# A two-layer perceiver block on one core: copies, row work and projections of the latent cross-attention in another order

### What does this kernel compute?

```python
# fourth: the latents attend to the context, 8 heads of 64
xn = layer_norm(x, gamma_x, beta_x)          # the context, 1024 rows a batch
ln = layer_norm(latents, gamma_l, beta_l)
q = (ln @ Wq).reshape(b, m, h, d)
k_x = rope_rotate_k(xn @ Wk); v_x = xn @ Wv  # halves of Wkv; k_l, v_l the same from ln, no rope
sim = jnp.einsum('bhid,bhjd->bhij', q * scale, concat(k_x, k_l))
attn = jax.nn.softmax(sim, axis=-1)
out = jnp.einsum('bhij,bhjd->bhid', attn, concat(v_x, v_l)) @ Wo
# fifth: attention among 64 latents of a batch, 16 heads of 64
attn = jax.nn.softmax(Q @ K / 8, axis=2)
x = X + gelu(attn @ V, approximate=False) @ Wpost
```

### What does the change do?

On ScalarE, the gelu of the fifth sublayer (`averages5`, at `n == 0`) and the copies of its keys (`keys5`, at `n == 4`) come before the step's exponentials instead of after them. On VectorE, what stood between the copies of the transposes and the next peak (normalizing and scaling context rows, the latents' first moments, the fifth sublayer's normalized rows and residual, in tiles 0 and 1 the rest of the third sublayer) comes before the copies; the residual of `outputs4` moves from the end of step 1 to behind the peak of step 2. On TensorE, `values4` comes before the next scores instead of after them. No instruction is added or taken away.

```diff
@@ scalar_program, the loop over t and n
             if t < T - 1 and n == 1:
                 latents4_deviation(t + 1, 2)
+            if t >= 2 and n == 0:
+                averages5(t - 2)
+            if t and n == 4:
+                keys5(t - 1)
             exponentials4(q)
             if n % 4 == 2 and b + 1 < B:
                 context_columns(b + 1)
 
             if t == 1 and n == 1:
                 squares(T - 1, TP[0])
-            if t >= 2 and n == 0:
-                averages5(t - 2)
...
-            if t and n == 4:
-                keys5(t - 1)
             if t and n == 5:
                 exponentials5(t - 1)
@@ vector_program, the loop over t and n
             peak4(q)
+            if t and n == 2:
+                outputs4(t - 1)
             if t < T - 1 and n == 0:
                 moments4(t + 1, k.x[:, t + 1, :])
...
             if t and n == 5:
                 weights5(t - 1)
-            transposed4(q)
 
             if t < T - 1 and n == 0:
                 latents4_first(t + 1)
...
             if t and n == 2:
                 rows_normed5(t - 1)
                 residual5(t - 1)
+            if t == 0 and n == 7:
+                rows_normed(k.xs3[:, :], T - 1, 2)
+
+            transposed4(q)
             if q >= 3 and n % 2 == 1:
                 values4(q // 2 - 1)
-            if t and n == 1:
-                outputs4(t - 1)
-            if t == 0 and n == 7:
-                rows_normed(k.xs3[:, :], T - 1, 2)
@@ tensor_program, the loop over t and n
             transposed4(q)
+            if q >= 3 and n % 2 == 1:
+                values4(q // 2 - 1)
             if q + 1 < 8 * T:
                 scores4(q + 1)
-            if q >= 3 and n % 2 == 1:
-                values4(q // 2 - 1)
             if t and n == 1:
                 outputs4(t - 1)
```

### What did one profiled run look like?

The page is one execution under the profiler, slowest core; times in us unless marked ns, Lnnn a source line. Parts: engine busy times, 40 slices in busy tenths (PEclk is TensorE's granted clock), DMA queues, the critical chain, the costliest instruction groups (busy, mean ns, idle before and its releaser), DMA issues.

```text
span 2300.4 us, 38097 instructions
## 1 busy us (share of the span) xinstructions
PE 2143.7 (93%) x15104; PEld 1796.9 (78%) x15104; DVE 1536.9 (67%) x3214; ACT 859.9 (37%) x1704; POOL 603.4 (26%) x508
## 2 busy tenths in 40 slices
PE   6999999999999999999979899999999989989899
PEld 5988988888888888988856667676776767667778
DVE  6877667676676776767667766666776676657442
ACT  2334343443433434335432434333433434334220
POOL 5334123342223431322232322222222112120000
PEclk8999999999999999999989999999999999999999
DMA  6110101101011001011232222213121211221243
GB/s 220 38 38 20 37 20 37 38 20 37 19 38 37 31 26 32 25 38 40 83 92 74 56 74 58 72 56 92 56 92 56 81 57 47 74 74 37 69 144 128
DMA packets 95792, 135.88 MB, mean 59 GB/s; under 512 B 7361, under 2 KB 81025, under 8 KB 95617
## 3 DMA queue, kind: packets, MB, share of 16 engines
q1 hardware_dynamic: 95040, 132.91, 18.9%
q10 hardware_dynamic: 576, 0.54, 0.1%
HBM read 132.26 MB, written 1.18 MB: 58 GB/s over the span
## 4 chain that ended last, share of the span: by engine, by line
PE 77%; DVE 15%; ACT 4%; issue 3%; ACTq 0%; DVEq 0%
PE bank L1811 14%; PE bank L1838 14%; PE bank L2139 11%; PE bank L1821 5%; PE bank L2082 4%; PE bank L2100 3%; PE bank L1784 2%; PE bank L2118 2%; DVE few L1370 2%; DVE ctx_buf L1183 2%; PE bank L2181 2%; PE bank L2166 1%; PE bank L1850 1%; PE bank L1857 1%; PE bank L2443 1%
## 5 line engine op out<-in xcount | busy, mean ns | idle before, releaser
L589 ACT ACTIVATE probT_high<-bank 128x512 fp32r<-128x512 f32 x256 | 139.2, 596 | 452.5 <-PE bank L1821 452.5
L1838 PE MATMUL bank<-probT_high,ctx_high 128*128 128x256 f32 x1024 | 296.1, 289 | 1.7 <-DVE probT_low L982 1.6
L1838 PE MATMUL bank<-probT_high,ctx_low 128*128 128x256 f32 x1024 | 288.5, 282 | 0.0
L1838 PE MATMUL bank<-probT_low,ctx_high 128*128 128x256 f32 x1024 | 288.5, 282 | 0.0
L2139 PE MATMUL bank<-probT,ctx_buf 128*128 128x256 f32 x1024 | 248.9, 399 | 32.4 <-ACT sm L784 21.6
L2139 PEld LDWEIGHTS bank<-probT,ctx_buf 128*128 128x128 f32 x1024 | 202.8, 201 | 71.0 <-ACT sm L784 24.1
L447 POOL TENSOR_TENSOR ctx_high<-ctx_raw,ones 128x512 fp32r<-128x512 f32 x64 | 72.7, 1136 | 705.9 <-DVE stats_c L900 705.9
L514 POOL TENSOR_TENSOR ctxT_low<-xn,ctxT_high 128x512 fp32r<-128x512 f32 x64 | 80.2, 1283 | 541.7 <-ACT ctxT_high L690 541.7
L1811 PE MATMUL bank<-ctxT_high,qp_high 128*128 128x512 f32 x512 | 213.8, 418 | 5.2 <-DVE qp_low L928 5.2
L715 ACT ACTIVATE prob<-bank,few 128x512 f32<-128x512 f32 x128 | 86.8, 683 | 335.8 <-DVE few L1378 335.8
L962 DVE TENSOR_REDUCE mx<-bank 128x1 f32<-128x1024 f32 x128 | 156.3, 1221 | 76.7 <-PE bank L1811 76.4
(11 more groups left out here) (335 smaller groups left out, 4473.9 us busy)
## 6 DMA issues: line engine op xcount, KB each, us to landing
ctxT_raw<-in_ctx_T SPq DMA_DIRECT2D x16, 1024.0 KB, 5.1
ctx_raw<-in_ctx SPq DMA_DIRECT2D x16, 1024.0 KB, 5.7
xn<-in_ctx_T SPq DMA_DIRECT2D x16, 1024.0 KB, 5.2
big<-stats_rows SPq DMA_DIRECT2D x64, 256.0 KB, 5.8
ctx_buf<-in_ctx SPq DMA_DIRECT2D x16, 1024.0 KB, 5.5
big<-in_L_attn_Wq SPq DMA_DIRECT2D x8, 1024.0 KB, 5.1
big<-in_L_ffn_W SPq DMA_DIRECT2D x8, 1024.0 KB, 7.8
big<-in_L_attn_Wpost SPq DMA_DIRECT2D x7, 1024.0 KB, 5.4
```

What stands on the lines that cost most here:

```text
L589: act.activation(k.probT1[0][:, hf * 4:(hf + 1) * 4, pr * P:(pr + 1) * P], TP[hf].rearrange("p (c q) -> p c q", c=4), ACT.Copy).then_inc(k ...
L1838: m = pe.matmul(U[:, kk * 2 * P:(kk + 1) * 2 * P], k.ctx_hl[b][a][:, c, kk * P:(kk + 1) * P], k.probT1[p][:, c, :], start=c == 0 and a + p ...
```

### How fast was the old version?

| | before |
|---|---|
| median of 3 runs | 2299.91 us (2294.4 to 2300.7) |
| profiled execution, its own time | 2301.7 us |
| profiled execution, span | 2300.4 us |
| TensorE matmul busy | 2143.7 us (93%) |
| VectorE busy | 1536.9 us (67%) |
| ScalarE busy | 859.9 us (37%) |
| GpSimd busy | 603.4 us (26%) |
| TensorE busy, 600 to 900 us (first sublayer) | 294.51 of 300 us |
| TensorE busy, 1360 to 1460 us (fourth sublayer) | 92.06 of 100 us |
| TensorE busy, 1760 to 1860 us (fourth sublayer) | 88.53 of 100 us |
| VectorE busy, 1760 to 1860 us | 64.14 of 100 us |
| ScalarE busy, 1760 to 1860 us | 36.56 of 100 us |

### What did the forecast say?

The prediction took TensorE to bound the fourth sublayer's 64 steps, busy about nine tenths of the time. Waits of 46.9 us removed, less 14 us of stalls, gave 33 us net, so 2267 us, range 2248 to 2286.

### Did it help?

The changed kernel takes 2224.03 us (median of 4 runs, 2221.53 to 2228.78) against 2300.3 us (4 runs, 2294.4 to 2304.3) before.

A forecast was written before the change was run, and what follows sets the result against it.

The forecast's parts named there:

- The waits for gelu and key copies: Fourth sublayer: TensorE's waits of 21.6 us for the gelu and 20.2 us for the key copies nearly all go, 41.8 us.
- The wait for the values' addition: Fourth sublayer: with values ahead of scores, VectorE finishes them while TensorE makes the scores, so 5.1 us go.
- VectorE's row work ahead of the copies: Fourth sublayer: most row work fits in VectorE's idle time; stalls where it does not fit cost 14 us in all.
- Step 5: Fourth sublayer, step already filled by other work: 1 us of stall per tile, 7 us over 7 tiles.
- step 2: Fourth sublayer, where the copies now also wait for ScalarE's square root: 0.5 us each, 3 us in all.
- the two places in the first two tiles: Tiles 0 and 1: third-sublayer work waits for ScalarE's root ahead of the copies, 2 us each, 4 us.
- Net 33 us: Whole kernel: 46.9 us of removed TensorE waits less 14 us of stalls gives 33 us, so 2267 us.
- The strongest way to the other side: All 16 batches: context-row scaling stands in full before the copies; 67 us of cost against 46.9, about 2320 us.

### Why was the prediction right about the direction and wrong about the size?

The main cause, shown: TensorE no longer waits for the gelu (21.6 us before) and for the copies of the fifth sublayer's keys (21.4 us), and its clock no longer falls to 1.2 GHz behind these waits, which is worth some 26 us more. Moving the gelu and the key copies ahead of the exponentials, and nothing else, took the kernel from 2300.3 to 2232.8 us, most of the way to 2224.0. Twelve useless matmuls in each of these waits, with the old order kept, took it to 2273.5 us (ratio 0.989): the waits stayed as long, the useless work came on top, and the other matmuls took some 32 us less.

- *The waits for gelu and key copies, 41.8 us, go.* Right. Neither is left in the trace after.
- *The wait for the values' addition, 5.1 us in the fourth sublayer, goes.* Right: 0.5 us of 5.8 over the whole span is left.
- *VectorE's row work ahead of the copies costs 14 us.* As a wait the sum was right, but in part by luck: TensorE waits 12.5 us for the copy, 23 times, at most 1.8 us. Step 5 was priced at 7 us and took 2.4, step 2 at 3 us and took 5.2, the two places in the first two tiles at 4 us and took 1.5; step 0, which the sum did not have, took 2.9, and one more step 0.6. As a cost to the whole it was too large: with the row work put back behind the copies the changed kernel took 2222.0 us instead of 2224.0, no difference that the runs can tell.
- *Net 33 us, so 2267 us, range 2248 to 2286.* Wrong, and this is the step that failed: the sum priced every wait at its own length and the slow clock behind it at nothing. TensorE's idle time fell by 46.6 us, 13 more than forecast: besides the waits named, one for the transposed latents fell from 7.0 to 0.6 us, with the residual's new place, and some small ones shrank. And its busy time, which the sum took as fixed, fell by 26.3 us. In the profile before, a granted clock of 0.97 in the fourth sublayer stood beside 1.00 in the first (600 to 900 us), and the same sixteen matmul entries took 6.62 us behind an idle time of 3.66 us and 3.72 us behind one of 2.48 us. With 26 us for that the forecast would have been about 2241 us: below its own range, and still 17 us above the 2224 us measured, 13 of them the idle time that it had not counted.
- *Not seen: the parts of the change overlap.* VectorE's row work stood between the copies of the transposes and the peak of the scores, and held back the exponentials, and with them the gelu. Moving it is a second cure for the gelu wait that ScalarE's reordering cures. From 2300 us, VectorE's part of the change alone gave 2272.0 us, TensorE's (values ahead of the scores) alone 2289.9, both together 2259.3, ScalarE's alone 2232.8, all three 2224.0. Beside ScalarE's part, the other two are worth about 9 us, not 41.
- *The strongest way to the other side*, row work that stands in full ahead of the copies and stalls TensorE for 67 us, did not come: the new wait stayed at 12.5 us.

The Trainium skill, TensorE: Matmul & The Clock Gate, Part 1, says that a TensorE that stands idle is throttled to 1.2 GHz and that activity gives the 2.4 GHz back, so that a loop with a regular wait pays for it again and again. The trace agrees that the clock falls behind idle time: its mean was 0.59 in the 7.5 us behind an idle time of 3.66 us. It was 1.00 behind one of 2.48 us, but the length of the idle time does not decide this alone, as the last section shows.

### What carries over to other kernels?

When a wait of the engine that bounds the kernel is to be removed, look at the granted clock and at the length of the same matmuls behind the wait: slow ones belong to its price, and here they added about 60% to it (26 us to 43). When a late result is to come earlier, follow the chain back past the instruction that stands directly ahead of it: here the gelu was late by ScalarE's own order and by VectorE's row work ahead of the exponentials, and the gains of two such cures must not be added. Filling the waits with useless matmuls, in place of removing them, kept the clock up and paid too, 29 us here.

### What did the runs show of the hardware that was not expected?

How long TensorE stood idle did not decide alone whether its clock fell. With TensorE's part of the change alone (first line) the sixteen matmul entries behind a gelu wait of 2.21 us took 5.41 us, at a mean clock of 0.68; with VectorE's part alone (second line) they took 3.72 us behind 2.17 us, at 1.00:

```profile
1660.68 5.41 PE L2139 MATMUL bank<-probT,ctx_buf 128*128 128x256 f32 x16 [2.21 <-ACT sm L784]
```

```profile
1655.81 3.72 PE L2140 MATMUL bank<-probT,ctx_buf 128*128 128x256 f32 x16 [2.17 <-ACT sm L784]
```

In the kernel before, an idle time of 2.89 us was followed by slow matmuls; with VectorE's and TensorE's parts together one of 2.90 us, at 1345.3 us, was not. What else decides it stays open. So whether a particular wait costs more than its length has to be read in the trace behind it.

The same four operations of VectorE on 128 x 256 took very different times in the kernel before:

```profile
1401.84 4.49 DVE L1183 TENSOR_SCALAR ctx_buf<-ctx_buf,mean_c,rstd_c 128x256 f32<-128x256 f32 x4
```

```profile
1655.40 1.36 DVE L1183 TENSOR_SCALAR ctx_buf<-ctx_buf,mean_c,rstd_c 128x256 f32<-128x256 f32 x4
```

Windows over just these two stretches (busy time of TensorE, its weight loads, VectorE, ScalarE, GpSimd, then clock, DMA share and GB/s):

```profile
1401.84:1406.33 4.49, 4.49 (x53) 3.27 (x45) 4.49 (x5) 0.23 (x1) 3.90 (x4) 1.00 0.41 39
1655.40:1656.76 1.36, 1.36 (x16) 0.31 (x8) 1.36 (x5) 0.22 (x1) 0.91 (x1) 1.00 0.75 82
```

GpSimd was busy for 3.90 of the 4.49 us, and for 0.91 of the 1.36 us. Over the whole kernel the trace says the same: of its 129 such operations 104 overlap no elementwise operation of GpSimd, and none of them took over 0.42 us; the 19 that took over 0.8 us, up to 1.49, lie under one for at least 88% of their time. A few lie under one and are fast all the same. In the changed kernel, where the row work has moved, 42 overlap and 40 of them took over 0.8 us, and VectorE's busy time rose by 30.7 us (1536.9 to 1567.6); with the row work back behind the copies it was 1537.9 us. The Trainium skill, GPSIMD Engine Reference, section 8, says that GpSimd shares its SBUF interfaces with VectorE, and that the contention is with VectorE instructions in a 2-port performance mode or with two SBUF inputs. The slow operations fit that, but they read one SBUF tensor, no trace here shows their mode, and no run took GpSimd's work away: that the two go together is shown, the mechanism is argued. It matters because the order of the row work decides whether such a stretch lies ahead of the peak: in the kernel before, the wait for the gelu was 3.66 us behind the slow stretch and 2.48 us behind the fast one.
